# An attention loop with four one-bank PSUM buffers for exp scores and three for max scores, and a prologue in another order

**Profiler page.** One profiled execution on the slowest core, in us unless ns is written; L12 is line 12 of the kernel. 1 busy time (PEld: TensorE's weight loads), 2 busy tenths in 40 slices (PEclk: granted clock), 3 DMA queues, 4 the chain that ended last, 5 costly groups with the idle time before them and its releaser, 6 DMA issues.

```text
span 831.3 us, 11735 instructions
## 1 busy us (share of the span) xinstructions
PE 693.5 (83%) x4303; PEld 373.0 (45%) x4303; DVE 573.7 (69%) x1082; ACT 409.9 (49%) x792; POOL 199.5 (24%) x229
## 2 busy tenths in 40 slices
PE   5299999999999999999976988925677798688891
PEld 3143333333333333333323676723146688357681
DVE  5377888888888888888605963333958866696331
ACT  1132877777777777777773211204754442331110
POOL 5233200000000000000101361444125465126142
PEclk9699999999999999999998998976789899799996
DMA  3230132223323337631000013020000000001313
GB/s 117 34 42 1 21 69 48 48 49 52 52 52 52 52 53 68 69 49 15 2 0 1 30 49 89 29 71 2 0 0 1 1 1 2 0 27 52 90 32 117
DMA packets 42944, 31.99 MB, mean 38 GB/s; under 512 B 10428, under 2 KB 38120, under 8 KB 42888
## 3 DMA queue, kind: packets, MB, share of 16 engines
q1 hardware_dynamic: 38456, 25.79, 17.5%
q0 software_dynamic: 2368, 4.41, 1.7%
q10 hardware_dynamic: 2064, 1.05, 0.4%
HBM read 12.74 MB, written 9.86 MB: 27 GB/s over the span
## 4 chain that ended last, share of the span: by engine, by line
PE 53%; DVE 19%; issue 9%; POOL 7%; ACT 5%; DMA 4%; SPq 2%; POOLq 0%; DVEq 0%; ACTq 0%
PE obank L1363 14%; PE ebank L1349 10%; PE mbank L1326 7%; PE tbank L1349 5%; POOL y_dram L647 4%; DVE before L858 4%; DVE xbc L971 4%; DVE before L856 2%; ACT probs L1121 2%; PE mbank L1497 1%; DVE stats L710 1%; PE mbank L1373 1%; PE mbank L1577 1%; PE obank L1381 1%; DVE xn L721 1%
## 5 line engine op out<-in xcount | busy, mean ns | idle before, releaser
L752 DVE TENSOR_REDUCE negmax<-mbank 128x2 f32<-128x1024 f32 x256 | 303.8, 1221 | 52.5 <-PE mbank L1326 52.1
L1121 ACT ACTIVATE probs<-ebank 128x512 f32<-128x512 f32 x336 | 189.7, 603 | 57.1 <-PE ebank L1349 37.5
L1363 PE MATMUL obank<-probs,values 128*32 128x512 f32 x1024 | 137.2, 608 | 8.6 <-ACT o_sb L1129 8.6
L1349 PE MATMUL ebank<-qs,ks 64*128 64x512 f32 x336 | 134.7, 474 | 3.2 <-ACT probs L1121 3.2
L1326 PE MATMUL mbank<-ks,qs 33*128 33x512 f32 x512 | 113.8, 429 | 15.8 <-DMA ks<-halves 15.7
L1121 ACT ACTIVATE probs<-tbank 128x512 f32<-128x512 f32 x176 | 106.4, 604 | 19.2 <-PE ebank L1349 16.9
L1349 PEld LDWEIGHTS ebank<-qs,ks 64*128 64x128 f32 x336 | 52.9, 184 | 95.9 <-ACT probs L1121 73.5
L1349 PE MATMUL tbank<-qs,ks 64*128 64x512 f32 x176 | 82.7, 470 | 1.6 <-ACT probs L1121 1.6
L1326 PEld LDWEIGHTS mbank<-ks,qs 33*128 33x128 f32 x512 | 51.3, 187 | 38.3 <-issue 28.8
L1349 PEld LDWEIGHTS tbank<-qs,ks 64*128 64x128 f32 x176 | 32.5, 185 | 52.2 <-ACT probs L1121 48.3
L636 POOL DMA_INDIRECT sorted_dram<-xn,slot x32 | 39.0, 1218 | 70.2 <-DVE slot L843 62.9
(11 more groups left out here) (233 smaller groups left out, 985.8 us busy)
## 6 DMA issues: line engine op xcount, KB each, us to landing
qs<-halves SPq DMA_DIRECT2D x64, 64.0 KB
ks<-halves SPq DMA_DIRECT2D x64, 64.0 KB
w<-in_L_ffn_W_dram SPq DMA_DIRECT2D x16, 256.0 KB, 4.6
sorted_dram<-zeros SPq DMA_DIRECT2D x2, 1120.0 KB, 13.2
y_dram<-y_sb SPq DMA_DIRECT2D x8, 256.0 KB, 2.6
gathered<-y_dram SPq DMA_DIRECT2D x8, 256.0 KB, 3.6
sorted_x<-sorted_dram SPq DMA_DIRECT2D x14, 129.0 KB, 2.4
x<-in_L_attn_a_x_dram SPq DMA_DIRECT2D x2, 512.0 KB, 5.6
```

The costliest lines, as they stand in the source:

```text
L752: dve.tensor_reduce(negmax[:, p % 2, :, h, i], mbank[:, max_item(m) % 2, :].rearrange("p (u n) -> p u n", u=2), AX.X, ALU.max, negate=True ...
L1121: act.activation(probs[:, s % PROB_RING, e % 2, e % 4 // 2 * HALF:(e % 4 // 2 + 1) * HALF], exp_bank[item % 3], ACT.Exp, scale=ATT_SCALE). ...
L1349: pe.matmul(exp_bank[item % 3], ks[k, slot, i * P:(i + 1) * P], qs[k, slot, h * HALF:(h + 1) * HALF], start=True, stop=True).then_inc(s_ef ...
L1363: ins = pe.matmul(bank[6][q:q + VCOLS, :], values_flat[:, v:v + VCOLS], probs[:, s % PROB_RING, u, h * HALF:(h + 1) * HALF], start=(i == 0 ...
```

**Starting point.**

- median of 3 runs: 833.39 us (830.74 to 833.58)
- profiled execution, its own time: 833.15 us
- span of its trace: 831.3 us
- busy in the span: PE, VectorE, ScalarE, GpSimd: 693.5, 573.7, 409.9, 199.5 us
- busy in 200 to 350 us: PE, VectorE, ScalarE: 144.92, 130.59, 115.69 us of 150
- granted TensorE clock, 200 to 350 us; 40 to 83 us: 1.00; 0.91 of full speed

**Reference program.**

```python
x = L0_attn_a_x                                   # (2, 1024, 128) float32
x = x + attn(layernorm(x), wq, wk, wv)            # 16 heads of 8, RoPE
x = x + experts(layernorm(x), ...)
x = x + state_space(layernorm(x), ...)
x = x + experts(layernorm(x), ...)

def attn(x, wq, wk, wv):
    xq, xk, xv = ((x @ w.T).reshape(B, S, 16, 8) for w in (wq, wk, wv))
    q, k = apply_rope(xq), apply_rope(xk)
    scores = einsum('bqhd,bkhd->bhqk', q, k) / sqrt(8)
    attn = softmax(scores, axis=-1)
    return einsum('bhqk,bkhd->bqhd', attn, xv).reshape(B, S, 128)
```

**Modification.**

- A max item is now one unit and 512 columns, one bank: VectorE takes 512 maxima of 512 columns in place of 256 of 2 x 512, and three banks rotate. The bank that comes free goes to the exp scores, which rotate over four.
- In a step, TensorE makes the third and fourth exp scores next to each other.
- `o_copy` comes before the exponentials of its step, not after two of them.
- In the prologue VectorE takes the layernorm of the second batch after the RoPE of the first; the operands of the first pair are loaded by two queues (SyncE's and ScalarE's); the ten matmuls into bank 6 that compute nothing needed are gone; the early projections are spread over more fills; the first row of maxima is transposed after 18 fills in place of 20, and the lead is 20 fills, made up to 22 in the first two steps.

```diff
--- before.py
+++ after.py
@@ -57,6 +57,7 @@
 MAX_FILLS = 2 * BT
 FILLS = PAIRS * MAX_FILLS
 LEAD = 22
+FIRST_LEAD = 20
 ATT_STEPS = PAIRS * BT
 OUT_STEP = 10
 ROWS_STEP = 2
@@ -209,7 +210,8 @@
         tbank = pb("tbank", [P, HALF])
         bank = [mbank[:, 0, 0:HALF], mbank[:, 0, HALF:SEQ], mbank[:, 1, 0:HALF], mbank[:, 1, HALF:SEQ],
                 ebank[:, 0, :], ebank[:, 1, :], obank[:], tbank[:]]
-        exp_bank = [bank[4], bank[5], bank[7]]
+        max_bank = bank[0:3]
+        exp_bank = [bank[4], bank[5], bank[7], bank[3]]
 
 
         s_const = sem("s_const")
@@ -329,15 +331,23 @@
 
         def max_item(m):
 
-            return m + max(0, (m - 2 * OUT_STEP - LEAD) // MAX_FILLS + 1)
+            return 2 * m + max(0, (m - 2 * OUT_STEP - LEAD) // MAX_FILLS + 1)
 
         def out_item(p):
 
-            return min(MAX_FILLS * p + 2 * OUT_STEP + LEAD, FILLS) + p
+            return 2 * min(MAX_FILLS * p + 2 * OUT_STEP + LEAD, FILLS) + p
 
         def exp_item(e):
 
             return e + 1 + min((e // 4 + ROWS_STEP) // BT, PAIRS - 1)
+
+        def early_at(i):
+
+            return 3 + (i - 2) * 4 // 3
+
+        def fills_by(s):
+
+            return min(LEAD + 2 * s, FIRST_LEAD + 3 * s, FILLS)
 
         def rows_item(p):
 
@@ -402,6 +412,18 @@
                     dense_stored.append(list(dense_total))
             stored.append(list(sparse_total))
 
+        def unit_rows(eng, p, u):
+
+            slot, b, h = p % QK_RING, p // (PAIRS // 2), (2 * p + u) % HEADS
+            cols, rows, top = slice(b * SEQ, (b + 1) * SEQ), slice(h * HD, (h + 1) * HD), SIDE * u
+            for c in range(2):
+                eng.dma_start(qs[top + c * 2 * HD:top + (c + 1) * 2 * HD, slot, :].bitcast(F32),
+                              halves[rows, 0, :, cols].bitcast(F32)).then_inc(s_load[slot], 16)
+            eng.dma_start(ks[top:top + 2 * HD, slot, :].bitcast(F32),
+                          halves[rows, 1, :, cols].bitcast(F32)).then_inc(s_load[slot], 16)
+            eng.dma_start(ks[top + 2 * HD:top + 4 * HD, slot, :].bitcast(F32),
+                          halves[rows, 1, ::-1, cols].bitcast(F32)).then_inc(s_load[slot], 16)
+
         block = ctx.enter_context(nc.Block())
 
         @block.sync
@@ -472,19 +494,8 @@
                     sp.wait_ge(s_efill, exp_item(4 * BT * (p - QK_RING + 1) - 1) + 1)
                 if p == PAIRS // 2:
                     sp.wait_ge(s_lo, 8)
...
+                for u in range(1 if p == 0 else 2):
+                    unit_rows(sp, p, u)
 
             def max_rows_in(p):
 
@@ -563,7 +574,7 @@
 
             pool.memset(ks[:].bitcast(F32), 1.0).then_inc(s_init, 1)
             pool.memset(qs[:].bitcast(F32), 0.0).then_inc(s_init, 1)
-            rsqrt(0, rstd)
+            rsqrt(0, rstd, [0])
             pool.memset(routerT[:], 0.0)
             pool.memset(wdtT[:], 0.0)
             pool.memset(values_flat[:, UNITS * BT * UCOL:], 0.0)
@@ -576,6 +587,7 @@
 
             for n in range(1, 5):
                 rope_sum(n)
+            rsqrt(0, rstd, [1])
 
             def rope_all(n):
 
@@ -722,10 +734,9 @@
                                             ALU.subtract, ALU.mult)
                 ins.then_inc(s_xn, 1)
 
-            for b in range(BATCH):
-                dve.wait_ge(s_xin[b], 16)
-                layernorm(b, 0)
-                normalise(b, 0)
+            dve.wait_ge(s_xin[0], 16)
+            layernorm(0, 0)
+            normalise(0, 0)
 
             def rope_products(n):
                 pos = slice((n - 1) % 2 * HALF, ((n - 1) % 2 + 1) * HALF)
@@ -744,26 +755,33 @@
                     rope_lo(n - 2)
             rope_lo(3)
             rope_lo(4)
+            dve.wait_ge(s_xin[1], 16)
+            layernorm(1, 0)
+            normalise(1, 0)
 
             def maximum(m):
 
                 p, i, h = m // MAX_FILLS, m % MAX_FILLS // 2, m % 2
-                dve.wait_ge(s_mfill, max_item(m) + 1)
-                dve.tensor_reduce(negmax[:, p % 2, :, h, i], mbank[:, max_item(m) % 2, :].rearrange("p (u n) -> p u n", u=2),
-                                  AX.X, ALU.max, negate=True).then_inc(s_mdone, 1)
-                if m % MAX_FILLS == 0 and p >= 1:
+                for u in range(2):
+                    item = max_item(m) + u
+                    dve.wait_ge(s_mfill, item + 1)
+                    dve.tensor_reduce(negmax[:, p % 2, u, h, i:i + 1], max_bank[item % 3],
+                                      AX.X, ALU.max, negate=True).then_inc(s_mdone, 1)
+                if m == MAX_FILLS - 1:
+                    both_halves(0)
+                if m % MAX_FILLS == 0 and p >= 2:
                     both_halves(p - 1)
 
             def both_halves(p):
 
-                dve.wait_ge(s_mdone, max_item(MAX_FILLS * (p + 1) - 1) + 1)
+                dve.wait_ge(s_mdone, max_item(MAX_FILLS * (p + 1) - 1) + 2)
                 past(dve, s_mp, p)
                 dve.tensor_tensor(maxall[:], negmax[:, p % 2, :, 0, :], negmax[:, p % 2, :, 1, :], ALU.min).then_inc(s_mm, 1)
 
             def out_of(p):
 
                 item = out_item(p)
-                src = mbank[:, item % 2, 0:HALF].rearrange("p (c u h e) -> p u h c e", c=4, u=2, h=HALVES)
+                src = max_bank[item % 3].rearrange("p (c u h e) -> p u h c e", c=4, u=2, h=HALVES)
                 dve.wait_ge(s_mfill, item + 1)
                 link(dve.reciprocal(orec[:, p % 2, :, :].rearrange("p u (h c) -> p u h c", h=HALVES), src[:, :, :, :, HD]))
                 if p >= 2:
@@ -775,12 +793,12 @@
                                             ALU.mult)
                 ins.then_inc(s_mdone, 1)
 
-            for m in range(LEAD):
+            for m in range(FIRST_LEAD):
                 maximum(m)
             for s in range(ATT_STEPS + OUT_STEP - BT + 1):
                 if s >= OUT_STEP and (s - OUT_STEP) % BT == 0:
                     out_of((s - OUT_STEP) // BT)
-                for m in range(2 * s + LEAD, min(2 * s + LEAD + 2, FILLS)):
+                for m in range(fills_by(s), fills_by(s + 1)):
                     maximum(m)
                 if 2 * s + LEAD + 2 == FILLS:
                     both_halves(PAIRS - 1)
@@ -1100,8 +1118,13 @@
 
             for n in range(1, 5):
                 rope_hi(n)
+            act.wait_ge(s_init, 2)
+            act.wait_ge(s_lo, 4)
+            unit_rows(act, 0, 1)
+            first_fill(0)
+            first_fill(1)
             transposed(0, [2, 3])
-            for i in range(EARLY_FILLS):
+            for i in range(2, EARLY_FILLS):
                 first_fill(i)
 
             def rows_out(p):
@@ -1110,7 +1133,7 @@
                 act.wait_ge(s_efill, item + 1)
                 if p >= 2:
                     act.wait_ge(s_mrow[(p - 2) % QK_RING], 32 * ((p - 2) // QK_RING + 1))
-                act.activation(maxrows[:, p % 2, :], exp_bank[item % 3][0:4 * BT, 0:P], ACT.Copy).then_inc(s_edone, 1)
+                act.activation(maxrows[:, p % 2, :], exp_bank[item % 4][0:4 * BT, 0:P], ACT.Copy).then_inc(s_edone, 1)
 
             def exponential(e):
 
@@ -1118,7 +1141,7 @@
                 act.wait_ge(s_efill, item + 1)
                 if e % 4 == 0:
                     past(act, s_pv, s - PROB_RING + 1)
-                act.activation(probs[:, s % PROB_RING, e % 2, e % 4 // 2 * HALF:(e % 4 // 2 + 1) * HALF], exp_bank[item % 3],
+                act.activation(probs[:, s % PROB_RING, e % 2, e % 4 // 2 * HALF:(e % 4 // 2 + 1) * HALF], exp_bank[item % 4],
                                ACT.Exp, scale=ATT_SCALE).then_inc(s_edone, 1)
 
             def o_copy(p):
@@ -1132,10 +1155,10 @@
             for s in range(ATT_STEPS):
                 if (s + ROWS_STEP) % BT == 0 and s + ROWS_STEP < ATT_STEPS:
                     rows_out((s + ROWS_STEP) // BT)
+                if s >= BT + 1 and (s - 1) % BT == 0:
+                    o_copy((s - 1) // BT - 1)
                 for e in range(4 * s, 4 * s + 4):
                     exponential(e)
-                    if e % 4 == 1 and s >= BT + 1 and (s - 1) % BT == 0:
-                        o_copy((s - 1) // BT - 1)
                 if 6 <= s < 10:
                     rope_hi(s - 1)
             o_copy(PAIRS - 1)
@@ -1296,8 +1319,6 @@
                 rhs = xnT[:, h * HALF:(h + 1) * HALF]
                 pe.matmul(bank[(2 * n) % 4], wT[:, side, :], rhs, start=True, stop=True)
                 pe.matmul(bank[(2 * n + 1) % 4], wT[:, 3 + side, :], rhs, start=True, stop=True).then_inc(s_proj, 1)
-            transpose_tiles(0, xn, range(2, 4))
-            pe.wait_ge(s_trc, 4)
             pe.wait_ge(s_projc, 4)
 
             def first_fill(i):
@@ -1320,21 +1341,20 @@
                 item, slot = max_item(m), p % QK_RING
                 if m % MAX_FILLS == 0:
                     pe.wait_ge(s_load[slot], 16 * 8 * (p // QK_RING + 1))
-                past(pe, s_mdone, item - 1)
                 for u in range(2):
+                    past(pe, s_mdone, item + u - 2)
```

(41 more changed lines are left out.)

**Outcome.** New time over old: 1.0227, so slower.

The changed kernel takes 851.25 us (median of 4 runs, 848.24 to 855.62) against 833.27 us before: ratio 1.0227, 95% interval 1.0166 to 1.0287. It is slower by 18 us. The profiled execution took 854.21 us (span 852.4).

What follows compares the result with a forecast made beforehand. The prediction took TensorE's order to set the pace before the change and VectorE to be the limit after it. Loop and prologue savings gave 833 - 15 - 12 = 806 us, between 790 and 822.

Steps and rivals of the forecast that it cites:

- That TensorE would run ahead and VectorE become the limit: Attention loop: TensorE no longer holds VectorE back, a pair falls from about 22.5 to 21.5 us, saving 14 to 16 us.
- The size of the work: Attention loop: a 512-column maximum takes an estimated 0.69 us alone and 0.61 us in a row, 32 in a pair.
- the 0.25 us that VectorE waited in each step: Attention loop before: VectorE waits 0.25 us after two maxima of 2.36 us, read as TensorE's order setting the 2.62 us period.
- The named way to the other side: Attention loop: 512-column maxima don't overlap, a pair takes 24 us, the time is about 845 us; slower was given 0.06.
- The end of a pair: Pair's end: VectorE's 2.3 us wait for the transposed output shortens with the earlier output copy, leaving about 0.9 us of waits.
- The prologue: Before the attention loop: exp scores begin about 14 us earlier, two missing fills take 2.4 us back; about 12 us saved.
- The first max score: Prologue: starts about 7 us before 39.98 us, through batch 1's layernorm off the path and two queues for the first load.
- the products that nobody reads: Prologue: each fill is paced by 0.42 + 1.05 us of TensorE, the second part an empty product that the change drops.
- two fills fewer: Prologue: exp scores start two fills earlier; the missing fills take 2.4 us back later.

**Why the prediction was wrong.**

**The main cause.** The changed kernel is 18 us slower because three one-bank max buffers are too few for TensorE's order. The last max fill of a step must wait for VectorE to free a bank, and TensorE then has 0.99 us of values product and 0.34 us of exp scores to do before the next max fill. VectorE runs dry for 0.45 us in every step, and a step takes 2.93 us in place of 2.62. Shown in three ways: with the first max fill moved ahead of the exp scores, and nothing else, the step fell to 2.69 us and the time from 851.25 to 822.37; with the fourth exp score put into that gap the step rose to 3.18 us and the time to 877.6; with the fourth max bank given back and the fourth exp score back in its old place, the step was 2.59 us and the time 817.52, 1.7% below the kernel before. Both belong together: with the bank given back alone the step was 2.83 us, because TensorE then waits at the fourth score for ScalarE, whose ring is down to three again. In numbers, all from profiled executions: at a granted clock of 1.00, 13 pairs took 316.1 us in the changed kernel, 292.7 before and 293.0 with the max fill moved, so the round costs some 23 us, of which the faster last steps give 5.4 back. That makes the 18.0 us by which the loop behind the first division grew. Ahead of it 8.0 us were lost where TensorE's clock was low (below), and the layers behind the attention, which the change does not touch, were 5.0 us shorter for a reason that stays open.

**That TensorE would run ahead and VectorE become the limit: this step failed.** The size of the work was right: four 512-column maxima took 2.48 us, 0.60 us apart, where 0.61 was forecast. What failed was the conclusion that 32 of them plus 2 us make a pair (21.5 us). A pair took 24.3 us: the three buffers hold 1536 columns ahead, where the two of before held 2048, and the forecast drew no round through a bank. Even with the fourth max bank and the old order a pair took 22.0 us: the round through ScalarE, 2.59 us a step, comes ahead of VectorE's 2.48. The forecast took the 0.25 us that VectorE waited in each step of the kernel before to mean that TensorE's order sets the pace. The pace before was a round as well, through ScalarE with three exp banks: the last steps took 2.60 us each with no max work at all. That TensorE showed as busy for 144.92 us of 150 didn't make it the limit. The Trainium skill, page "Trainium Kernel Development and Optimization", section Performance Expectations, calls matmul busy time a bad metric for the distance to the roofline; the trace agrees: in the changed kernel TensorE showed as busy for 5.00 of 5.00 us where a step took 4.59 us at half clock.

**The named way to the other side didn't happen.** It was that the 512-column maxima would not overlap, 0.69 us each, and the time be about 845 us. They overlapped as reckoned; that the time came near 845 us is chance.

**The end of a pair was mis-sized.** VectorE's wait for the transposed output was taken as 2.3 us a pair, the mean of 16. The waits inside the loop were 0.81 us; the longest, 17.4 us, lay in the last pairs, where nothing else was to do; a mean must be checked against the longest before it is spent per iteration. In the changed kernel, with the earlier output copy, they were 0.38 us: 0.4 us a pair gained, not 1.4. The copy was not put back alone.

**The prologue was mis-sized.** It was to gain 12 us. Its direction was right: with four max banks and the old place of the fourth score, the first exp score came at 64.43 us in place of 75.04 and the first division 7.3 us earlier, half of the 14.5 us that this kernel gained (832.05 to 817.52). In the changed kernel the first exp score came 7.5 us earlier, not 14, in two parts. The first max score came 4.0 us earlier, not 7. After the layernorm of the second batch was moved, the chain ran through the projections on TensorE (13.7 to 21.0 us), so the first load started only 0.7 us earlier; with two queues it then landed in 8.5 us, not 11.8. The other 7 us were to come from leaving out the products that nobody reads and from two fills fewer, and 3.5 came. The forecast put such a product behind every fill, but only the last ten of the 22 had one; the others had projections, which are still needed. And the three max banks hold up the fills here too: up to the transpose of the first row of maxima 18 of them took 28.2 us (20 took 31.7 before), and 25.1 us with four max banks and the old place of the fourth score.

**The clock wasn't in the forecast.** In the profiled execution of the changed kernel TensorE's clock fell to 1.2 GHz at 65.5 us, after a stretch in which it waited for maxima (it was busy for 0.57 us of the microsecond from 60 us and 0.49 us of the one from 63), and stayed there for 41 us; steps of 4.59 us cost about 13 us by estimate. It is a second cost and not the main cause: from 200 to 350 us the clock was 1.00 in both kernels, and a pair took 24.3 us against 22.5. It is part of the gains above, though: with the first max fill moved forward the clock was down for 20.5 us only and the first division came 10.2 us earlier, and of the 29 us some 23 are the step's. With seven filler matmuls put back the clock fell 11 us later, for some 14 us, and the first division came 4.1 us earlier in the profiled execution, but the time over the runs was 857.38 us, no better. How long it stays down differs between kernels and between executions (14 us with four max banks and the old place of the fourth score, 68 us with four max banks alone); what decides that stays open.

**What to carry to other kernels.**

Draw the ring before giving away a bank: from the consumer that frees a bank, through the producer's next fill and all that stands behind it in the producer's order, back to the consumer. If that round is longer than the consumer's work, the engine with the most work isn't the limit, and what is moved out of the round pays in every step (here 0.34 us of exp scores, by which the step fell from 2.93 to 2.69 us and 13 pairs by 23 us). The Trainium skill, page "Trainium Kernel Development and Optimization", section Best Practices, says that consistent bubbles can mean that SBUF or PSUM ran out; the trace agrees: the 0.45 us before every group of four maxima was one, and with the fourth max bank and the old order VectorE's idle time before the maxima fell from 69.4 to 27.9 us in all.

**What was not expected of the hardware.**

- A step with TensorE shown as fully busy (4.00 of 4.00 us) can go on at a granted clock of 0.50 for 68 us; that was with four max banks and the fourth exp score next to the third, and this kernel took 844 us in one execution and 856 in another, with mean clocks of 0.924 and 0.907.
- A 512-column maximum from PSUM takes 684 ns by itself (the mean of 512) and 0.60 us in a row, so two of them cost only 0.06 us more than one of 1024 columns (1.14 us in a row).
